# Smaller Wo tiles in three buffers, and the second Hadamard block's eviction and store on other engines

**Profiler page.** How to read it: one execution, slowest core, us unless ns; L and a number is a source line. 1 busy time by engine, 2 the same in 40 slices (tenths; PEclk the granted TensorE clock), 3 DMA queues, 4 the chain that set the end, 5 groups by cost and what they waited for, 6 DMA issues and landing times.

```text
span 2940.7 us, 27417 instructions; the slowest of 8 cores (2891.3 to 2940.7 us)
## 1 busy us (share of the span) xinstructions
PE 2547.1 (87%) x10676; PEld 1050.9 (36%) x10676; DVE 429.2 (15%) x384; ACT 440.7 (15%) x662; POOL 137.5 (5%) x250
## 2 busy tenths in 40 slices
PE   2899999998896679865899999999999558898988
PEld 0333333343342214322344444444444104343433
DVE  1312222222001232004000100000100000000000
ACT  1222222211200030001111111111111350000000
POOL 1000000000000000010000000000000001111111
PEclk9788899998898769987999999999999759999999
DMA  9322222001245404461543434444343598898987
GB/s 149 76 52 52 53 58 58 29 33 47 75 137 99 91 15 136 115 110 34 100 98 83 103 81 101 90 90 103 79 104 77 162 303 216 211 218 213 225 208 201
DMA packets 142894, 329.58 MB, mean 112 GB/s; under 512 B 14208, under 2 KB 30592, under 8 KB 133040
## 3 DMA queue, kind: packets, MB, share of 16 engines
q0 software_dynamic: 40240, 143.24, 27.8%
q1 hardware_dynamic: 63360, 125.84, 14.2%
q10 hardware_dynamic: 39168, 58.74, 5.6%
HBM read 412.19 MB, written 58.72 MB: 160 GB/s over the span
## 4 chain that ended last, share of the span: by engine, by line
PE 74%; DMA 13%; DVE 5%; ACT 4%; issue 2%; ACTq 0%; POOL 0%; DVEq 0%; POOLq 0%; SPq 0%
PE pp L362 16%; PE pp L740 15%; PE pp L726 15%; PE pp L838 13%; PE pp L514 7%; PE pp L548 3%; DMA arena<-woT 2%; DMA h_scratch<-h2s 2%; DVE mx_parts L432 2%; DMA arena<-w2H 1%; DMA arena<-h_scratch 1%; DMA h64p_t<-h64p 1%; ACT xsq L268 1%; DMA xr<-xH 1%; ACT h2s L804 1%
## 5 line engine op out<-in xcount | busy, mean ns | idle before, releaser
L838 PE MATMUL pp<-arena 128*128 128x512 bf16 x2048 | 458.4, 386 | 47.7 <-DMA arena<-w2H 19.3
L362 PE MATMUL pp<-arena 128*128 128x512 bf16 x2048 | 479.5, 400 | 0.0
L726 PE MATMUL pp<-arena 128*128 128x512 bf16 x1024 | 388.8, 382 | 13.6 <-DVE arena L659 13.6
L726 PE MATMUL pp<-y2h,arena 128*128 128x512 bf16 x1024 | 388.0, 382 | 12.7 <-DMA arena<-w1H 12.7
L740 PE MATMUL pp<-y2h,arena 128*128 128x512 bf16 x1024 | 388.6, 382 | 3.0 <-DMA arena<-w3H 3.0
L740 PE MATMUL pp<-arena 128*128 128x512 bf16 x1024 | 385.6, 379 | 0.0
L838 PEld LDWEIGHTS pp<-arena 128*128 128x128 bf16 x2048 | 200.4, 99 | 306.1 <-issue 78.2
L362 PEld LDWEIGHTS pp<-arena 128*128 128x128 bf16 x2048 | 207.3, 102 | 272.7 <-issue 115.2
L514 PE MATMUL pp<-arena 128*128 128x512 bf16 x1024 | 233.2, 389 | 9.8 <-DVE arena L528 7.1
L757 DVE TENSOR_TENSOR sg<-sg,pp 128x512 bf16<-128x512 bf16 x128 | 88.0, 687 | 844.5 <-PE pp L740 837.8
L548 PE MATMUL pp<-arena 128*128 128x512 bf16 x512 | 139.7, 434 | 62.9 <-DMA arena<-woT 47.0
(11 more groups left out here) (86 smaller groups left out, 1112.5 us busy)
## 6 DMA issues: line engine op xcount, KB each, us to landing
arena<-h_scratch SPq DMA_DIRECT2D x160, 512.0 KB, 5.0
arena<-w1H POOLq DMA_DIRECT2D x32, 1024.0 KB, 8.9
arena<-w3H POOLq DMA_DIRECT2D x32, 1024.0 KB, 14.2
arena<-w2H POOLq DMA_DIRECT2D x128, 256.0 KB, 5.6
arena<-xH POOLq DMA_DIRECT2D x8, 2048.0 KB, 16.6
v_scratch<-v_sb ACTq DMA_DIRECT2D x128, 128.0 KB, 1.8
arena<-woT POOLq DMA_DIRECT2D x32, 512.0 KB, 5.9
arena<-v_scratch SPq DMA_DIRECT2D x64, 256.0 KB, 2.7
```

Of the source, the lines that this page charges most:

```text
L362: lambda e, pv=pv, c=c, ts=ts, ob=ob, y1=y1: e.matmul(bank[pv][:, :], y1[:, c, ts * 128:(ts + 1) * 128], wv_r[:, c, ob * TT:(ob + 1) * TT] ...
L726: lambda e, c=c, k=k, j=j, tt=tt: e.matmul(bank[tt][:, :], w1_sb[k][:, c, j * 128:(j + 1) * 128], y2rhs(c, tt), start=(c == 0), stop=(c == ...
L838: lambda e, bk=bk, oc=oc, tt=tt, k=k, bj=bj, bp=bp: e.matmul(bank[bk][:, :], w2_sb[k][:, bj * 512 + oc * 128: bj * 512 + (oc + 1) * 128], ...
```

**Starting point.**

| what | value |
|---|---|
| time, median of 2 runs | 3063.68 us (2912.34 and 3215.02) |
| time of the profiled execution | 2942.29 us |
| its span, slowest core (core 1) | 2940.7 us |
| spans of the 8 cores | 2891.3 to 2940.7 us |
| TensorE busy | 2547.1 us, 87% |
| VectorE busy | 429.2 us, 15% |
| ScalarE busy | 440.7 us, 15% |
| GpSimd busy | 137.5 us, 5% |
| mean granted TensorE clock, core 1 | 0.902 |

**Reference program.**

```python
x = x + attn(layernorm(x))       # scores from rank-64 q and k, softmax,
                                 # v = x @ Wv.T, out @ Wo.T
y = layernorm(x)
hidden = silu(y @ W1.T) * (y @ W3.T)     # [tokens, 8192]
hidden = fwht(hidden)                    # times 1/sqrt(8192)
x = x + hidden @ W2.T
```

**Change tried.** The Wo tile is one chunk of 128 rows in place of two, with three buffers in place of two, and each tile is freed after its own eight matmuls. In the first part of `phase_e`, blocks with bj = 1 are evicted by VectorE in place of ScalarE, and stored from the sync queue in place of the scalar queue. The wait ahead of the W2 product names all four store semaphores in place of two.

```diff
-        wo_sb = [carve(ar2, 24576 + i * 4096, BF16, [128, 2048]) for i in range(2)]
+        wo_sb = [carve(ar2, 24576 + i * 2048, BF16, [128, 1024]) for i in range(3)]
...
-                    for dp in range(8):
-                        k = (oB * 8 + dp) % 2
+                    for dc2 in range(16):
+                        k = (oB * 16 + dc2) % 3
                         ev_wol = P.dma("gpsimd", f"wo{k}", wo_sb[k][:, :],
-                                       woT_src[:, 2 * dp:2 * dp + 2, oB * 1024:(oB + 1) * 1024],
+                                       woT_src[:, dc2, oB * 1024:(oB + 1) * 1024],
...
-                    ev_ev = P.emit("scalar",
-                                   lambda e, pp=pp, kb=kb: e.activation(
-                                       h2_sb[kb][:, :], pair[pp][:, :], AF.Copy, scale=FWHT_SCALE),
-                                   waits=_maxev(ev_mm, ev_h2_free[kb]), inc="ac")
+                    if bj == 0:
+                        ev_ev = P.emit("scalar",
+                                       lambda e, pp=pp, kb=kb: e.activation(
+                                           h2_sb[kb][:, :], pair[pp][:, :], AF.Copy, scale=FWHT_SCALE),
+                                       waits=_maxev(ev_mm, ev_h2_free[kb]), inc="ac")
+                    else:
+                        ev_ev = P.emit("vector",
+                                       lambda e, pp=pp, kb=kb: e.tensor_scalar_mul(
+                                           h2_sb[kb][:, :], pair[pp][:, :], FWHT_SCALE),
+                                       waits=_maxev(ev_mm, ev_h2_free[kb]), inc="dv")
...
-                    ev_st = P.dma("scalar", f"h2_{kb}", h2_dram[b * 128:(b + 1) * 128, :], h2_sb[kb][:, :],
+                    ev_st = P.dma("scalar" if bj == 0 else "sync", f"h2_{kb}",
+                                  h2_dram[b * 128:(b + 1) * 128, :], h2_sb[kb][:, :],
                                   waits=_maxev(ev_ev))
...
-            ev_h2st_all = [P.now("h2_0"), P.now("h2_1")]
+            ev_h2st_all = [P.now(f"h2_{i}") for i in range(4)]
```

More of the change, by code:

```diff
@@ L413, in phase_b @@
             ev_vt_free = [None, None, None, None]
-            ev_wo_free = [None, None]
+            ev_wo_free = [None, None, None]
             ev_xr_free = [None, None]
@@ new lines, in phase_b @@
+                                                    state["a_pe"] if (hf == 0 and oB == 0 and dc2 < 3) else None))
+                        for oc in range(8):
+                            ev_womm = P.emit("tensor",
+                                   lambda e, oc=oc, k=k, dc2=dc2: e.matmul(
+                                       bank[oc][:, :],
+                                       wo_sb[k][:, oc * 128:(oc + 1) * 128],
+                                       oa_sb[:, dc2, :],
+                                       start=(dc2 == 0), stop=(dc2 == 15)),
+                                   waits=_maxev(ev_wol if oc == 0 else None,
+                                                ev_oa_ev[dc2] if oc == 0 else None,
+                                                ev_bank_free[oc] if dc2 == 0 else None),
+                                   inc=("pe" if oc == 7 else None))
```

**Outcome.** Run time went up by 4.7%.

| | before | after |
|---|---|---|
| median | 2921.21 us (10 runs) | 3061.89 us (12 runs) |
| median of the runs that the ratio rests on | 2913.85 us (6 runs) | 3051.29 us (7 runs) |
| lowest | 2911.64 us | 3037.82 us |
| span of the profiled execution, slowest core | 2940.7 us (core 1) | 3057.6 us (core 0) |

The change made the kernel slower: the ratio after to before is 1.0469, 95% interval 1.0439 to 1.0499, about 137 us (3051.29 - 2913.85 = 137.4). In some executions, whichever the kernel, the cores of one die or of both had a lower granted clock and took some per cent longer, as in the 3215.02 us behind the median of 3063.68 us shown ahead, and the ratio, the second row of the table and every median and difference from here on leave these out.

What follows compares the result with a forecast made beforehand. Loads held behind odd stores were to make the Hadamard pass one chain: from 2912 to 2942 us, about 152 us more there and 10 us off in Wo give about 3068 us, between 3015 and 3130 us.

Steps and rivals of the forecast that it cites:

- The length of a pair: First Hadamard pass, last stage: load 4.23 us, four matmuls 2.1, VectorE eviction 1.22, about 0.6 more, together 8.2 us.
- the rest, for which no row stood: First Hadamard pass: about 0.6 us a pair for three handovers and the odd store moving ahead of the load.
- The forecast of 262 us for the pass: First Hadamard pass: 32 pairs as chains take 262 us in place of 109.6, about 152 us more.
- the busy row: Pass before the change: DMA engines 90% busy, TensorE little; load queue up to three tiles ahead of the work.
- Halving ScalarE's work: First Hadamard pass: splitting evictions between ScalarE and VectorE is worth nothing on the chain of a pair.
- 10 us were taken off: Projection by Wo: smaller loads into three buffers save 10 us, between 25 us off and 10 us on.
- the start of the sum: Whole kernel before the change: an undisturbed time of 2912 to 2942 us, from which the forecast total was built.
- The way to the other side: Transfers, not issue order, bound the pass: it keeps 110 us, Wo gives back up to 40 us, total 2885 us.

**Why the prediction was right.**

**The cause.** In the first Hadamard pass of the last stage, 32 pairs of blocks are loaded, multiplied, evicted and stored. The prediction said that the store of each odd block, put on the queue that carries the loads, waits there for its eviction and keeps the next load behind it, so that three load buffers hide nothing. This is the main cause of the outcome: the pass took 257.3 us in place of 109.6, and the kernel 3051.29 us in place of 2913.85. It was shown from both sides. With only the odd store moved back to the scalar queue the kernel took 2898.66 us, and with only the loads issued two pairs earlier on the same queue 2899.88 us; with the eviction given back to ScalarE but the store left in front of the load it stayed at 3056.55 us (a single run).

**The length of a pair.** It summed 8.2 us for a pair, and 8.22 were measured (mean of 31 rounds, core 0). The load was taken as 4.23 us and its median was 4.4; four matmuls as 2.1 us and they took 1.88; the VectorE eviction was estimated from an addition of the same size as 1.22 us and took 1.225; the rest, for which no row stood, was taken as 0.6 us and is 8.38 - 4.57 - 1.88 - 1.24 = 0.69 in the pair shown. The errors are small and of both signs, so that the sum came so near is in part luck. The forecast of 262 us for the pass, 152 us more, compares with 257.3 us, 147.7 more: it counted 32 loads, but the first one landed before the pass begins, as it did in the kernel before. Taking the load's time from the first load of the pass, and not from its median of 6.1 us in the busy pass before, was right because the change itself empties the DMA engines: their share fell from 0.90 to 0.40.

**What the busy row was said to show.** The prediction called TensorE little busy in the pass of before; the row has 62.73 of 109.60 us, 57%. That loads run up to three tiles ahead follows from the program's three buffers and not from that row. Neither enters the sum.

**The eviction on VectorE.** Halving ScalarE's work was said to be worth nothing on this chain. This step missed, though on the slowest core it does not show: 257.3 us with the work split, 259.3 us with all of it on ScalarE, where the loads landed in 3.9 us in place of 4.4. Over the eight cores the pass took, from first to last store, 234 to 256 us with the split and 250 to 258 us without. When ScalarE evicts both blocks of a pair, the second eviction waits behind the first and its store's issue; VectorE can start at once, about 0.5 us a pair (an estimate from one pair of each). With the odd store on the scalar queue there is a small gain as well: 101.7 to 104.8 us with the split against 106.4 to 108.3 us without, and totals of 2898.66 and 2907.31 us, of which the intervals against before overlap.

**The Wo stage.** 10 us were taken off, between 25 off and 10 on, a figure that was not worked out from rows; the Wo part with the wider wait measured 9 us off (1 to 17). The Wo loads landed 5.0 us after issue in place of 5.9, and TensorE's idle time for them fell from 47.0 us to between 35.5 and 42.1 us in the kernels with smaller Wo tiles (slowest core of each).

**The wait ahead of W2.** The prediction did not price it. From the issue of the last store to the first W2 matmul the cores took 3.4 to 4.1 us with two semaphores named and 6.0 to 7.1 us with four (6.1 to 7.8 with the smaller Wo tiles and the four semaphores alone), about 3 us more.

**The total.** Forecast 3068 us; measured 3061.89 us over all runs and 3051.29 us over those that the ratio rests on. Most of the 17 us between lies in the start of the sum: it began from the middle of 2912 to 2942 us, but the 2942 us were an execution with a stretch at a lower clock, and the kernel before takes 2914 us. The other 4 us are the load counted too many. The way to the other side, that the queue would be held only briefly because transfers bound the pass, did not come about. It would have needed the loads to be issued in time. Where the order allowed that, the DMA engines were 0.91 to 0.92 busy, and the total came to 2899 to 2900 us.

In "Issuing engines are not separate DMA queues" of "DMA: Bandwidth & Descriptors", the Trainium skill says that DMAs issued from several engines run on the same 16 DMA engines and interleave. The runs agree: with the loads ahead, the pass moved 300 GB/s with the odd stores on the sync queue, and 307 GB/s with all of them on the scalar queue. The same section says that issuing from several engines saves only the sequencer's time. For the engines' bandwidth this holds here, but the measured 153 us between two queues for one store is no matter of bandwidth: it is what a waiting instruction does to those behind it in the same program. The rule "Overlap DMA with compute" in "Rules for kernel authors" of the same page of the Trainium skill, to issue the DMA early and to wait late, describes the repair that gave 151 us back.

**What to carry to other kernels.**

Before a DMA is moved to another queue to relieve an engine, look at what stands behind it there: a store that waits for compute, placed in front of the next prefetch, made three buffers do the work of one here. Price it as one full chain (load, compute, eviction, issue) for each round, with the load's time from a stretch where the DMA engines are quiet, and compare with the round of now. Count the loads that lie inside the stretch. If the queue must be shared, issue the loads for the coming rounds first; and in the profile look for idle compute engines together with a DMA share that fell (here from 0.90 to 0.40), for here that meant order and not capacity.

**What the runs showed of the hardware that was not expected.**

The cores ran the serial pass at different speeds. In the traced execution of the kernel after, a load of the pass landed (medians) 4.4 us after issue on cores 0 and 1, 4.1 us on cores 2 and 3, and 3.6 to 3.7 us on cores 4 to 7, and from first to last store the pass took 256, 247 and 234 to 238 us. Why stays open, and it is no fixed trait of a die: with ScalarE evicting everything and the same order of loads and stores, all eight cores had 3.6 to 3.9 us and 250 to 258 us. While the DMA engines were 0.90 busy, in the kernel before, the eight cores took 106.9 to 111.5 us from first to last store. The time of the kernel is that of its slowest core, so a chain of loads taken one at a time is priced with the load's time on the slowest core.

Issuing ahead made each load slower and the pass over twice as fast: with the loads two pairs ahead, a load took 6.3 us to land (median) and the pass 108.4 us; one at a time, 4.4 us and 257.3 us. The time of one transfer says little of a stage until it is seen how many are under way.
